# A two-layer graph attention kernel on one core: exponentials up to four pairs ahead where no scores are made, a denser change of layers with two more staging buffers, and layer 1's row work spread over more steps

## The chip, the cores and the metric

One core of a Trainium2 chip runs the whole program. The metric is the device time of one execution in microseconds (us), the median of several runs on the same chip. The engines run their own queues side by side and meet at semaphores: TensorE (PE: matmuls; PEld: its weight loads), VectorE (DVE), ScalarE (ACT), GpSimd (POOL), and SyncE (SP), which here only issues DMAs.

## The reference

4096 rows of 256 numbers pass two attention layers, each followed by an addition and a layer norm. All is float32. Cut to what matters:

```python
def _L0_gnn_ref(adj_matrix, x, masked_x, ...):
    lQ, lK, lV = masked_x @ Wlq, x @ Wlk, x @ Wlv + blv
    local_scores = where(adj_matrix, lQ @ lK.T * scale, -1e9)
    max_score = maximum(max(local_scores, axis=1), maximum(global_scores, es))
    le, ge, ee = exp(local_scores - max_score), exp(global_scores - max_score), exp(es - max_score)
    denom = sum(le, axis=-1) + ge + ee
    res = le / denom @ lV + ge / denom * gV + ee / denom * eV
    return maximum(res, masked_x)

def _L1_gnn_ref(neuron_states, adjacency, Wq, Wk, Wv):
    q, k, v = (neuron_states @ W.T for W in (Wq, Wk, Wv))
    scores = where(adjacency.T, q @ k.T, -1e30)
    return where(adjacency.T, softmax(scores, axis=1), 0.0) @ v

x = _layernorm(x + _L0_gnn_ref(adj, x, L0_gnn_masked_x, ...))
x = _layernorm(x + _L1_gnn_ref(x, adj, L1_gnn_Wq, L1_gnn_Wk, L1_gnn_Wv))
```

## The kernel before

**Tiling.** A layer is cut into 8 blocks of 512 query rows (`BLOCKS`), a block into 16 pairs of 128-key chunks (`PAIRS`). Pair g runs from 0 to 255 (`TOTAL`) through both layers; layer 0 has 0 to 127 (`STEPS` is 128). Blocks 0 to 7 are layer 0, 8 to 15 layer 1. Each float32 operand is kept as a high half (rounded) and a low half (the rest), and a product is made of three matmuls: high x high, high x low, low x high. The high half is an activation on ScalarE (`L860` in the profile), the low half a subtraction on VectorE (`L1013`) or, for the probabilities, on GpSimd (`probs_low`, `L567`).

**A step.** All engines walk through steps t = -20 to 255. Step t holds the value product of pair t (TensorE, 24 matmuls into `ps_acc`: `L776` to `L778`) and then the scores of pair t + 20 (`LEAD`; 12 matmuls of 512 columns, `L618`). The pairs lie in 20 slots of SBUF in between. For pair t + 20 ScalarE makes the mask (`mask_pair`); in the next step VectorE adds it to both halves of the scores (`mask_scores`, `L1067`) and takes the running maximum (`L1083`). When a block's 16 pairs are there, its maximum goes through `max_transposes` (`L753`), a reduction and a copy that spreads it (`set_max`, `L1090`, `L1100`), and `max_broadcast` (`L759`) into a bank of PSUM. For pair t + 2 VectorE subtracts that maximum (`shift_scores`, `L1112`), ScalarE takes the exponential (`exp_pair`, `L907`) and the high half (`probs_high`), GpSimd the low half. `probs_hi` and the values' ring `vring` have three buffers (`RING`), so the high half of pair g waits for the value product of pair g - 3.

**Banks.** Scores and all other products but the value products rotate through three banks of PSUM (`SBANKS`). `free_bank` lets TensorE write the n-th filling when VectorE is done with number n - 3. The order of the fillings is written out by hand once more in `Banks`.

**Value-only steps.** Layer 1's scores need layer 1's keys, and these the finished rows of layer 0, so `scored_at` gives none for pairs 140 to 147 (`BETWEEN`): steps 120 to 127 hold value products only, as do the last twenty, 236 to 255. Between step 127 and step 128 stands a batch: 16 products with the value weights (`value_products`, one pair of key chunks each, stored to DRAM through `vring` by SP's `store_v`), the scores of the eight pairs of `BETWEEN`, the last group of keys, and block 8's maximum.

**Row work.** A finished block's accumulator is copied out by ScalarE (`acc_rows`) and passes VectorE's `epilogue`, one piece e in step 16(b+1) + e: for layer 0 weights, edge and global terms, product (`add_product`, `L1158`), maximum, addition, statistics; for layer 1 weights, product, statistics. GpSimd makes the inverse deviation (`inverse_std`), VectorE `set_shift` (`L1188`), ScalarE `norm` (`L931`), SP stores. Keys of layer 1 are made from the stored rows (`keys_at`: steps 96 to 104, 109, 125, and the last group in the batch). Rows for queries come at steps 16b - 25 (`rows_at`). The values of layer 0 are made in steps -19 to -4 (`values_at`).

The last block's maximum is taken out of turn: pairs 238 and 239 are both shifted in step 236, ahead of it. In code:

```python
                if p is not None and t != TOTAL - LEAD + 1:
                    shift_scores(p)
                if t == TOTAL - LEAD:
                    shift_scores(p + 1)
```

## Time and profile before

| | us |
|---|---|
| median of 3 runs | 1677.21 (1676.96 to 1677.96) |
| profiled execution | 1676.4 |
| its span, first to last instruction | 1674.6 |
| TensorE busy | 1628.3 |
| VectorE busy | 1199.1 |
| ScalarE busy | 894.9 |
| GpSimd busy | 671.9 |
| mean granted TensorE clock | 0.995 |

The profiled execution is 0.8 us under the median, and 1.8 us of it lie outside the span. Busy shares are averages over stretches that have different limits. A busy TensorE is one whose records overlap or touch; the clock of a stretch is 1.00 at 2.4 GHz, and a part of it at 1.2 GHz lowers it. Times in the rows count from the span's start.

### The profile page before, as it was taken

The numbers are of one execution on the slowest core, as the hardware profiler recorded it, in microseconds if no ns is written. First come the engines' busy times: TensorE is split into PE (matmuls) and PEld (weight loads), VectorE is DVE, ScalarE is ACT, GpSimd is POOL, SyncE is SP. The second block draws the span as 40 slices with busy tenths as digits, with TensorE's granted clock in tenths as the row PEclk, the third lists the DMA queues.
The fourth block names the chain that finished last, engine by engine and source line by source line (L and its number), as shares of the span: only waits on it lengthen the run. The fifth ranks groups of instructions, "written<-read, shape, count | busy, mean of one in ns | idle before, by whom it ended". The sixth has DMA issues, their size and how long they took to land.

```text
span 1674.6 us, 25813 instructions
## 1 busy us (share of the span) xinstructions
PE 1628.3 (97%) x10372; PEld 1470.1 (88%) x10372; DVE 1199.1 (72%) x1615; ACT 894.9 (53%) x987; POOL 671.9 (40%) x314
## 2 busy tenths in 40 slices
PE   7999999999999999999999899999999999999987
PEld 5888899898989999888898788989989898989987
DVE  4677688786877878788684776767767676767774
ACT  3335555555545555555555465555556555555554
POOL 4004344343444434344343053444444343444456
PEclk9999999999999999999999999999999999999999
DMA  8344354544445455454345643334434334334344
GB/s 259 122 133 139 108 140 132 159 138 145 132 128 152 133 145 152 138 161 144 132 132 170 218 125 116 125 114 133 127 120 127 121 116 130 122 114 138 121 141 150
DMA packets 179479, 232.31 MB, mean 139 GB/s; under 512 B 75040, under 2 KB 137888, under 8 KB 179360
## 3 DMA queue, kind: packets, MB, share of 16 engines
q1 hardware_dynamic: 179360, 230.66, 46.0%
q8 instruction: 82, 1.34, 0.3%
q14 instruction: 37, 0.30, 0.1%
HBM read 183.37 MB, written 30.47 MB: 128 GB/s over the span
## 4 chain that ended last, share of the span: by engine, by line
PE 87%; DVE 6%; ACT 3%; issue 2%; POOL 1%; DMA 1%; SPq 0%; POOLq 0%; DVEq 0%; ACTq 0%
PE ps_s L618 46%; PE ps_acc L776 13%; PE ps_acc L778 13%; PE ps_acc L777 13%; DVE slots L1112 1%; ACT slots L907 1%; DVE slots L1067 1%; POOL probs_lo L567 1%; ACT probs_hi L860 1%; DVE run L1083 1%; DVE keys_lo L1013 1%; DVE accs L1158 1%; PE ps_s L753 0%; DVE q_split L1013 0%; DMA xslab<-in_x_dram 0%
## 5 line engine op out<-in xcount | busy, mean ns | idle before, releaser
L567 POOL TENSOR_TENSOR probs_lo<-slots,probs_hi 128x1024 fp32r<-128x1024 f32 x256 | 632.6, 2473 | 950.3 <-ACT probs_hi L860 950.2
L618 PE MATMUL ps_s<-q_split,keys_hi 128*128 128x512 f32 x2048 | 644.0, 396 | 9.8 <-DVE keys_lo L1013 5.0
L907 ACT ACTIVATE slots<-slots 128x1024 f32<-128x1024 f32 x256 | 271.7, 1061 | 614.0 <-DVE slots L1112 614.0
L776 PE MATMUL ps_acc<-vring,probs_hi 128*128 128x258 f32 x2048 | 584.7, 285 | 10.3 <-POOL probs_lo L567 5.7
L778 PE MATMUL ps_acc<-vring,probs_lo 128*128 128x258 f32 x2048 | 581.6, 284 | 0.0
L777 PE MATMUL ps_acc<-vring,probs_hi 128*128 128x256 f32 x2048 | 579.5, 283 | 0.0
L1067 DVE TENSOR_TENSOR slots<-ps_s,mask 128x512 f32<-128x512 f32 x512 | 350.2, 689 | 277.5 <-PE ps_s L618 274.4
L618 PEld LDWEIGHTS ps_s<-q_split,keys_hi 128*128 128x128 f32 x2048 | 366.2, 188 | 87.2 <-DVE q_split L1013 10.1
L776 PEld LDWEIGHTS ps_acc<-vring,probs_hi 128*128 128x128 f32 x2048 | 387.8, 189 | 21.6 <-issue 12.5
L618 PE MATMUL ps_s<-q_split,keys_lo 128*128 128x512 f32 x1024 | 403.1, 394 | 0.0
L777 PEld LDWEIGHTS ps_acc<-vring,probs_hi 128*128 128x128 f32 x2048 | 391.6, 191 | 10.3
L778 PEld LDWEIGHTS ps_acc<-vring,probs_lo 128*128 128x128 f32 x2048 | 390.2, 191 | 0.0
L1112 DVE TENSOR_TENSOR slots<-slots,ps_s 128x1024 f32<-128x1024 f32 x256 | 308.7, 1210 | 12.0 <-PE ps_s L759 11.4
L1083 DVE TENSOR_TENSOR run<-run,slots 128x1024 f32<-128x1024 f32 x224 | 294.7, 1316 | 1.1
L860 ACT ACTIVATE probs_hi<-slots 128x1024 fp32r<-128x1024 f32 x256 | 271.6, 1061 | 11.7 <-PE ps_acc L778 3.7
L860 ACT ACTIVATE mask<-adj 128x1024 bf16<-128x1024 uint8 x256 | 266.8, 1044 | 3.2 <-DVE slots L1067 3.1
L618 PEld LDWEIGHTS ps_s<-q_split,keys_lo 128*128 128x128 f32 x1024 | 192.3, 188 | 43.9
L1013 DVE TENSOR_TENSOR q_split<-ps_s,q_split 128x512 fp32r<-128x512 f32 x48 | 30.9, 685 | 66.2 <-ACT q_split L860 66.2
L860 ACT ACTIVATE vring<-ps_s 128x512 fp32r<-128x512 f32 x32 | 19.1, 599 | 60.0 <-PE ps_s L618 54.1
L618 PE MATMUL ps_s<-w_v,keys_hi 128*128 128x256 f32 x256 | 47.7, 285 | 0.9 <-DVE vring L1013 0.6
L618 PEld LDWEIGHTS ps_s<-w_v,keys_hi 128*128 128x128 f32 x256 | 40.0, 189 | 3.8 <-DVE slots L1067 1.6
L860 ACT ACTIVATE q_split<-ps_s 128x512 fp32r<-128x512 f32 x48 | 26.0, 593 | 31.6 <-PE ps_s L618 31.6
(117 smaller groups left out, 696.1 us busy)
## 6 DMA issues: line engine op xcount, KB each, us to landing
vring<-v_kept SPq DMA_DIRECT2D x256, 514.0 KB, 3.5
v_kept<-vring SPq DMA_DIRECT2D x32, 514.0 KB, 3.8
adj<-in_adj_dram SPq DMA_DIRECT2D x64, 256.0 KB, 3.9
rows_max<-in_L_gnn_masked_x_dram SPq DMA_DIRECT2D x16, 512.0 KB, 5.9
xslab<-in_x_dram SPq DMA_DIRECT2D x8, 512.0 KB, 8.3
e_kept<-ebuf SPq DMA_DIRECT2D x8, 512.0 KB, 3.7
ebuf<-e_kept SPq DMA_DIRECT2D x8, 512.0 KB, 5.0
x_rows<-accs SPq DMA_DIRECT2D x8, 512.0 KB, 6.5
```

Of the source, the lines that this page charges most:

```text
L567: nc.gpsimd.tensor_tensor(probs_lo[:, g % SLOTS], pair_slot(g), f32(probs_hi[:, g % RING]), ALU.subtract).then_inc(p_lo, 1)
L618: last = nc.tensor.matmul(dst, lhs(i, h), rhs(j, h), start=n == 0, stop=n == len(terms) - 1)
L776: nc.tensor.matmul(acc[:, j, 0:W], hi, v[:, 0:W], start=first, stop=False, skip_group_check=True)
L777: nc.tensor.matmul(acc[:, j, 0:D], hi, v[:, W:ROW], start=False, stop=False, skip_group_check=True)
L778: return nc.tensor.matmul(acc[:, j, 0:W], lo, v[:, 0:W], start=False, stop=final, skip_group_check=True)
L860: return nc.scalar.activation(dst, src, ACT.Copy, **kw)
L907: nc.scalar.activation(pair_slot(g), pair_slot(g), ACT.Exp).then_inc(exped, 1)
L1013: return nc.vector.tensor_tensor(dst, src, f32(hi_half), ALU.subtract)
L1067: nc.vector.tensor_tensor(slots[:, g % SLOTS, par * QB:(par + 1) * QB], bank(n), mask[:, g % 2, par], ALU.add).then_inc(bank_done, 1)
L1083: nc.vector.tensor_tensor(run[:], run[:], pair_slot(g), ALU.max).then_inc(run_step, 1)
L1112: nc.vector.tensor_tensor(s, s, by, ALU.subtract).then_inc(shifted, 1)
L1158: ins = nc.vector.scalar_tensor_tensor(out=accs[:, j, 0:D], in0=accs[:, j, 0:D], scalar=rden[:, j:j + 1], in1=tile_of(plus, j), op0=ALU.mu ...
```

## The change

The change does six things, all of them to order and timing; the arithmetic stays.

- `shifted_at` is no longer t + 2 for all. `shift_steps` writes a table `SHIFTS`: at two places a step of blocks 7 and 14 shifts and exponentiates two pairs instead of one (`DOUBLE`), so from then on they are up to four pairs ahead; the last block starts in step 238 as before and takes two pairs at two places. The high and low halves stay at t + 2 (`split_at`). Block 14 is wholly shifted by step 235, so nothing is shifted in 236.
- ScalarE splits keys and rows ahead of `probs_high` in a step that has scores; exponentials of later pairs come behind it.
- The values of layer 0 are made two steps later, and in a step behind rows, edges, queries and the maximum's transposes. Keys group 5 of layer 1 moves from step 109 to 111.
- In the batch twelve value products come in a row, then the first two pairs' scores; two staging buffers in free slots of SBUF join `vring`'s three; a store's load waits for its own buffers alone. Transposes and broadcast of block 8's maximum come one pair earlier.
- Layer 1's `add_product` becomes `add_product_of`, one tile of four a step; what follows it moves three steps back (statistics, `inverse_std`, `norm`, the store).
- GpSimd does a step's low half before its `inverse_std`.

```diff
+def split_at(step):
     g = step + 2
     return g if 0 <= g < TOTAL and g not in (STEPS, STEPS + 1) else None
+def shift_steps():
+    steps = {}
+    for b in range(2 * BLOCKS):
+        g, step = b * PAIRS, b * PAIRS - 2
+        if b == BLOCKS:
+            g, step = STEPS + 2, STEPS
+        elif b == 2 * BLOCKS - 1:
+            step = TOTAL - LEAD + 2
+        n = 0
+        while g < (b + 1) * PAIRS:
+            count = 2 if n in DOUBLE.get(b, ()) else 1
+            steps[step] = tuple(range(g, g + count))
+            g, step, n = g + count, step + 1, n + 1
+    return steps
+DOUBLE = {BLOCKS - 1: (3, 6), 2 * BLOCKS - 2: (3, 6), 2 * BLOCKS - 1: (1, 3)}
...
-    return {STEPS - 19: (1, 5), STEPS - 3: (1, 6)}.get(step)
+    return {STEPS - 17: (1, 5), STEPS - 3: (1, 6)}.get(step)
-    return step + 19 if 0 <= step + 19 < PAIRS else None
+    return step + 17 if 0 <= step + 17 < PAIRS else None
...
-            return (layer * STEPS + i) % RING
+            if layer == 0:
+                return (i + 2) % RING
+            return (0, 1, 2, 3, 4, 0, 1, 2, 3, 4, 0, 1, 4, 2, 0, 1)[i]
...
# ScalarE, step(t)
-                g = shifted_at(t)
+                early = scored_at(t) is not None
+                g = split_at(t)
+                for p in shifted_at(t):
+                    if p == g:
+                        exp_pair(p)
+                if early:
+                    if keys_at(t):
+                        keys_high(*keys_at(t))
+                    if rows_at(t):
+                        rows_high(rows_at(t))
                 if g is not None:
-                    exp_pair(g)
                     probs_high(g)
+                for p in shifted_at(t):
+                    if p != g:
+                        exp_pair(p)
...
# TensorE, the batch
             for i in range(12):
                 value_products(1, i)
-                if i in (5, 8):
-                    scores(BETWEEN[i // 8])
+            scores(BETWEEN[0])
+            scores(BETWEEN[1])
             key_products(1, BLOCKS - 1)
...
+            max_transposes(BLOCKS)
             scores(BETWEEN[4])
-            max_transposes(BLOCKS)
+            max_broadcast(BLOCKS)
             scores(BETWEEN[5])
-            max_broadcast(BLOCKS)
...
# VectorE, epilogue of layer 1
-                    elif e == 2:
-                        add_product(b)
-                    elif e == 3:
+                    elif 2 <= e < 2 + QT:
+                        add_product_of(b, e - 2)
+                    elif e == 6:
                         row_stats(b)
-                    elif e == 4:
+                    elif e == 7:
                         row_aggr(b)
-                    elif e == 6:
+                    elif e == 9:
                         set_shift(b)
```

ScalarE's order in steps 97 and 98, before. `slots<-slots` is the exponential, `probs_hi` the high half of the probabilities, `keys_hi` that of a group of keys:

```order
L860 ACTIVATE mask<-adj_57 128x1024
L907 ACTIVATE slots<-slots 128x1024
L860 ACTIVATE probs_hi<-slots 128x1024
L860 ACTIVATE keys_hi<-ps_s 128x512 x2
L860 ACTIVATE mask<-adj_57 128x1024
```

And in the change:

```order
L905 ACTIVATE mask<-adj_57 128x1024
L954 ACTIVATE slots<-slots 128x1024
L905 ACTIVATE keys_hi<-ps_s 128x512 x2
L905 ACTIVATE probs_hi<-slots 128x1024
L905 ACTIVATE mask<-adj_57 128x1024
```

The two activations of the keys stand one place earlier.

ScalarE from the queries of step 122 to the end of the value-only steps at the change of layers, before (`q_split` are the queries, `accs<-accs,shift,rstd` is the norm):

```order
L860 ACTIVATE q_split<-ps_s 128x512 x2
L907 ACTIVATE slots<-slots 128x1024
L860 ACTIVATE probs_hi<-slots 128x1024
L931 ACTIVATE accs<-accs,shift,rstd 128x256 x4
L907 ACTIVATE slots<-slots 128x1024
L860 ACTIVATE probs_hi<-slots 128x1024
L907 ACTIVATE slots<-slots 128x1024
L860 ACTIVATE probs_hi<-slots 128x1024
L860 ACTIVATE keys_hi<-ps_s 128x512 x2
```

And in the change:

```order
L905 ACTIVATE q_split<-ps_s 128x512 x2
L905 ACTIVATE probs_hi<-slots 128x1024
L954 ACTIVATE slots<-slots 128x1024
L978 ACTIVATE accs<-accs,shift,rstd 128x256 x4
L905 ACTIVATE probs_hi<-slots 128x1024 x2
L905 ACTIVATE keys_hi<-ps_s 128x512 x2
```

One exponential stands behind the queries, where there were three.

VectorE from the last block's maximum to the row products of block 14, before (`run_one` is the end of the running maximum, `max_rows` its spread copy, `accs<-accs,rden,rows_max` the row product):

```order
L1086 TENSOR_TENSOR run_one<-run 128x512
L1112 TENSOR_TENSOR slots<-slots,ps_s 128x1024 x2
L1090 TENSOR_REDUCE row_max<-ps_s 128x4
L1100 COPY max_rows<-row_max 128x512
L1112 TENSOR_TENSOR slots<-slots,ps_s 128x1024 x4
L1131 TENSOR_SCALAR den<-accs 128x4
L1133 RECIPROCAL rden<-den 128x4
L1112 TENSOR_TENSOR slots<-slots,ps_s 128x1024
L1158 SCALAR_TENSOR_TENSOR accs<-accs,rden,rows_max 128x256 x4
L1112 TENSOR_TENSOR slots<-slots,ps_s 128x1024
```

And in the change:

```order
L1148 TENSOR_TENSOR run_one<-run 128x512
L1152 TENSOR_REDUCE row_max<-ps_s 128x4
L1162 COPY max_rows<-row_max 128x512
L1174 TENSOR_TENSOR slots<-slots,ps_s 128x1024 x6
L1193 TENSOR_SCALAR den<-accs 128x4
L1195 RECIPROCAL rden<-den 128x4
L1174 TENSOR_TENSOR slots<-slots,ps_s 128x1024
L1222 SCALAR_TENSOR_TENSOR accs<-accs,rden,rows_max 128x256
L1174 TENSOR_TENSOR slots<-slots,ps_s 128x1024
L1222 SCALAR_TENSOR_TENSOR accs<-accs,rden,rows_max 128x256
```

The two shifts between the maximum and its reduction are gone, and one row product stands between two shifts where four did.

## Rows read from the trace of the kernel before

**Rows 1.** Busy time in six stretches: us, engines (instructions), clock, DMA share, GB/s.

```profile
core 0: us, PE busy (x) PEld busy (x) DVE busy (x) ACT busy (x) POOL busy (x), PEclk, DMA share, GB/s
0.00:132.60 132.60, 117.21 (x660) 99.23 (x660) 84.03 (x134) 48.55 (x72) 19.08 (x21) 1.00 0.58 174
132.60:140.20 7.60, 4.63 (x26) 4.50 (x26) 6.47 (x5) 6.49 (x7) 7.30 (x3) 0.78 0.22 62
...
728.60:828.40 99.80, 95.61 (x609) 84.94 (x608) 76.52 (x105) 53.53 (x63) 36.67 (x17) 1.00 0.47 144
...
879.20:911.00 31.80, 28.81 (x213) 27.89 (x212) 11.51 (x17) 16.53 (x20) 16.51 (x9) 0.95 0.55 176
911.00:965.50 54.50, 48.86 (x306) 42.60 (x304) 41.35 (x70) 24.51 (x36) 3.62 (x3) 1.00 0.60 209
...
1602.20:1666.80 64.60, 58.58 (x466) 57.45 (x465) 38.08 (x44) 39.79 (x42) 45.37 (x22) 0.97 0.49 156
```

**Rows 2.** Timeline of PE, a usual step: start, length, line, operation, count.

```profile
154.23 0.28 PE L776 MATMUL ps_acc<-vring,probs_hi 128*128 128x258 f32 x1
...
157.11 0.63 PE L618 MATMUL ps_s<-q_split,keys_hi 128*128 128x512 f32 x2
...
159.88 0.29 PE L776 MATMUL ps_acc<-vring,probs_hi 128*128 128x258 f32 x1
```

**Rows 3.** Timeline of PE at value product 0; in brackets idle before, releaser.

```profile
135.73 0.36 PE L776 MATMUL ps_acc<-vring,probs_hi 128*128 128x258 f32 x1 [2.97 <-issue]
```

**Rows 4.** Timelines at steps 23, 100 and 109, in this order.

```profile
280.80 0.74 PE L618 MATMUL ps_s<-q_split,keys_hi 128*128 128x512 f32 x2 [0.17 <-DVE q_split L1013]
...
758.99 1.06 ACT L860 ACTIVATE keys_hi<-ps_s 128x512 fp32r<-128x512 f32 x2
...
759.60 1.29 DVE L1013 TENSOR_TENSOR keys_lo<-ps_s,keys_hi 128x512 fp32r<-128x512 f32 x2 [1.56 <-ACT keys_hi L860]
...
760.34 0.72 PE L618 MATMUL ps_s<-q_split,keys_hi 128*128 128x512 f32 x2 [1.02 <-DVE keys_lo L1013]
...
820.87 0.73 PE L618 MATMUL ps_s<-q_split,keys_hi 128*128 128x512 f32 x2 [2.10 <-DVE keys_lo L1013]
```

**Rows 5.** Timelines in the value-only steps at the change of layers.

```profile
895.14 1.06 ACT L907 ACTIVATE slots<-slots 128x1024 f32<-128x1024 f32 x1 [2.07 <-DVE slots L1112]
...
899.87 0.36 PE L776 MATMUL ps_acc<-vring,probs_hi 128*128 128x258 f32 x1 [2.12 <-POOL probs_lo L567]
```

**Rows 6.** Timelines in the batch.

```profile
921.12 1.66 DVE L1158 SCALAR_TENSOR_TENSOR accs<-accs,rden,ebuf 128x256 f32<-128x256 f32 x4
...
940.45 0.77 PE L643 MATMUL ps_s<-ident,accs 128*128 128x128 f32 x5 [2.65 <-ACT accs L931]
```

**Rows 7.** Timelines of PE and DVE in the last value-only steps.

```profile
1602.19 2.34 DVE L1112 TENSOR_TENSOR slots<-slots,ps_s 128x1024 f32<-128x1024 f32 x2
...
1604.68 1.08 PE L753 MATMUL ps_s<-ident,run_one 128*128 128x128 f32 x4 [2.27 <-DVE slots L1112]
...
1616.59 0.36 PE L776 MATMUL ps_acc<-vring,probs_hi 128*128 128x258 f32 x1 [0.78 <-ACT accs L860]
...
1619.81 7.45 DVE L1158 SCALAR_TENSOR_TENSOR accs<-accs,rden,rows_max 128x256 f32<-128x256 f32 x4
...
1633.17 0.36 PE L776 MATMUL ps_acc<-vring,probs_hi 128*128 128x258 f32 x1 [1.88 <-POOL probs_lo L567]
...
1636.79 2.36 DVE L1188 SCALAR_TENSOR_TENSOR shift<-mean_var,rstd 128x4 f32<-128x4 f32 x1 [3.44 <-POOL rstd L575]
...
1649.12 0.36 PE L776 MATMUL ps_acc<-vring,probs_hi 128*128 128x258 f32 x1 [0.86 <-POOL probs_lo L567]
```

**Rows 8.** The page's costliest groups: busy, mean ns of one | idle before, releaser.

```profile
L567 POOL TENSOR_TENSOR probs_lo<-slots,probs_hi 128x1024 fp32r<-128x1024 f32 x256 | 632.6, 2473 | 950.3 <-ACT probs_hi L860 950.2
...
L1067 DVE TENSOR_TENSOR slots<-ps_s,mask 128x512 f32<-128x512 f32 x512 | 350.2, 689 | 277.5 <-PE ps_s L618 274.4
```

**Rows 9.** One line's instructions, the running maximum: ns min/median/max.

```profile
L1083 DVE TENSOR_TENSOR run<-run,slots x224: 1206/1218/3418, 40.6 to 1600.3; 128x1024 f32<-128x1024 f32 x112
```

**Rows 10.** The page's DMA issues: KB each, us to landing.

```profile
v_kept<-vring SPq DMA_DIRECT2D x32, 514.0 KB, 3.8
```

More of the change, by code:

```diff
@@ L136, in __init__ @@
                 self.halves("queries", queries_at(step))
+            if values_at(step) is not None:
+                self.add("values", 0, values_at(step))
             if scored_at(step) is not None:
@@ L369, in stored, with last_stored @@
             return mine.index((layer, i)) + 1
+        def last_stored(layer, k):
+            return max(stored(layer, i) for i in range(PAIRS) if staged(layer, i) == k)
         def block_rows(t, b):
@@ L604, in _ @@
                 step(t)
+            staging_set()
             inverse_std(BLOCKS - 1)
```

134 lines of the change are left out of this document (75 added, 59 removed).

## The prediction, made before the change was run

> **What bounds the kernel now.** I first read busy time by stretch [rows 1]. TensorE is busy for 1628.3 of the 1674.6 us of the span. The six stretches shown hold 37.2 of the 46.3 us in which it is not, and 7.8 more stand behind the last matmul, which the change leaves alone. So time can come only from these: 15.4 us idle before 132.6, 3.0 at the first value product, 4.2 of the 99.8 us in which layer 1's keys are made, 3.0 in the value-only steps at the change of layers, 5.6 in the batch of layer 1's values, 6.0 in the last value-only steps. Three of the rows also show a clock below 1.00: 7.60 x (1 - 0.78) = 1.7 us lost, 31.8 x (1 - 0.95) = 1.6, 64.6 x (1 - 0.97) = 1.9. Those are short drops from 2.4 to 1.2 GHz right behind a wait.
>
> Then the step [rows 2]: a value product starts at 154.23, its scores at 157.11, the next value product at 159.88, so 2.88 + 2.77 = 5.65 us; a step without scores is 2.88. One value matmul starts each 0.12 us, so a product with the value weights (12 matmuls of 256 columns) takes 1.43. A score matmul starts 2.77/12 = 0.23 us after the one before but its record lasts 0.39. So a wait that the trace prints as idle costs 0.16 more, and about 0.1 for the restart (0.73 for the first two matmuls, where 0.62 is usual).
>
> **The change part by part.** Nothing is taken from or added to TensorE; only waits can change, and each is priced where it stands.
>
> (a) *Value products two steps later at the start.* Value product 0 waits 2.97 us [rows 3] at the end of the chain maximum, broadcast, shift, exponential, high half, low half. That chain hangs on the broadcast in step -2. One value product of weights now stands behind the broadcast and one between the transposes and it, where both stood ahead. The chain is as long as before, the cover 1.43 longer: -1.4, gap 1.7. Each stretch of [rows 1] whose clock is below 1.00 holds a wait of over 2.1 us ([rows 3, 5, 7]), and the one with a 2.10 us wait [rows 4] has 1.00. Behind 1.7 us I expect no drop: -1.7. Further up, rows and edges no longer wait behind values; of the 15.4 us [rows 1] I estimate -1.0 (bounds 0 and -3).
>
> (b) *Keys and rows split before the high half of the probabilities.* ScalarE makes the high half of the probabilities first and only then, at 758.99, the keys' [rows 4], though they lay ready; VectorE follows at 759.60, and the second half of the scores, which needs that bank of three, starts at 760.34 after 1.02 idle. One activation of 1.06 (the length of the one in [rows 5]) earlier, the wait is 0.0 to 0.2. The same holds for the rows of blocks 2 to 7: 0.17 idle + 0.27 = 0.44, six times, -2.6. In the keys' stretch: 4.19 idle + 6 x 0.27 = 5.8, of which 2.10 + 0.27 is the key group at 820.87, behind the maximum of the same step; it moves two steps on, where no maximum is. I leave 0.6: -5.2. The high half comes 1.1 to 1.9 us later for it; the low half then ends some 8 us into a step and is wanted 11.3 us after the step's start, so that costs nothing. Without this cover it would cost those 1.9.
>
> (c) *Exponentials four pairs ahead, change of layers.* Before, exp(125) waited for a shift queued behind the query split, at 895.14 [rows 5], and value product 125 waited 2.12. Now the shifts of 124 to 127 are done before the queries arrive. I follow it on the old clock: from 879.2, three products and the queries (2.77) end at 890.6, ScalarE's two copies at 891.9, high(125) at 893.0, GpSimd's low(125) at 895.4, wanted at 896.4; then exp(127), the norm (an estimate of two activations, 2.1) and high(126) end at 897.2, low(126) at 899.6, wanted at 900.2; low(127) at 902.1, wanted at 903.0. No wait is left, so 2.99 idle, 0.5 of restarts and 1.6 of clock go: -5.1. Margins are 0.6 to 1.0 us.
>
> (d) *The dense batch.* The waits sum to 5.64 idle + 1.3 = 6.9; the largest, 2.65, is keys 7 waiting for the norm [rows 6], which now comes one value earlier, with no scores between. But VectorE becomes the limit: twelve low halves at 0.61 net (two in 1.29, [rows 4]), and row pieces (three of 1.66, as the one at 921.12, two of 1.2, then 1.4, 0.8, 0.4 and 0.2) are 17.6 us against 12 x 1.43 = 17.2 on TensorE, and VectorE starts 2 us late; the three banks take up 1.3. I get 2.1 of waits from value 5 to value 9, and 0.3 at the scores: left 2.4, -4.5. Bounds: all of it stays (0), or none (-6.9).
>
> (e) *The last value-only steps* [rows 7]. Before: 2.27 idle at the transposes, because two shifts (2.34, at 1602.19) stand between the maximum and them; 0.78 at pair 240 for ScalarE's copy of the accumulator; 1.88 behind four row products of 7.45 us; 0.86 behind a shift of the rows that took 2.36. Now no shift stands ahead of the transposes (left 0.3), and the drop of the clock goes. The copy of the maxima still meets a subtraction of GpSimd: left 0.5. Pair 240 gets worse: exp(242), 1.06, now stands ahead of the copy, so 1.65 instead of 0.94. The row products, one a step, delay no shift that is due within three steps: the 1.88 goes. The last wait stays: the rows' statistics now reach GpSimd behind low(250), the shift of the rows waits for low(251) to end, and exp(254), norm and high(253) are late by it: 1.0. Before 8.8 in all (6.02 idle, 1.9 clock, the rest restarts), left 3.5: -5.3.
>
> (f) *Costs that the trace shows only in part.* With exponentials ahead, ScalarE makes high(t+2) at the step's start, so GpSimd's subtraction (2.47 us, [rows 8]) runs from 1.3 to 3.8 us into the step, and VectorE's running maximum is due at 2.0. That maximum takes 1.22 us by the median and 3.42 at most [rows 9]. Cost: nothing if VectorE catches up, as with 5.65 a step it can where no rows are due; at most (2.5 - 1.2) x 7 = 9 us in steps 113 to 119, less some 4.7 us by which VectorE may lag before a bank is missed (three banks give it one step of 5.65, less a masking of 0.69 and the signals). I put 2.0 between these ends, nearer nothing, as two steps of three have room. The Trainium skill, SBUF — State Buffer, "Who interferes with whom", says that a VectorE instruction with two SBUF inputs blocks with a GpSimd instruction that reads SBUF, for its whole length; the trace agrees (four row products took 7.45 us here [rows 7] beside GpSimd, and 1.66 us in the batch [rows 6], where it is idle). The rule alone, a collision in every step ahead, would give the first rival's time.
>
> Sum: 1.4 + 1.7 + 1.0 + 2.6 + 5.2 + 5.1 + 4.5 + 5.3 - 2.0 = 24.8 us. The profiled execution took 1676.4 us (span 1674.6), 0.8 under the median 1677.2. 1677.2 - 24.8 = **1652.4 us**.
>
> **The rivals.**
> *VectorE falls behind (1659 us).* Maxima and row products both land under GpSimd: a step of 1.38 (two maskings of 0.69, [rows 8]) + 1.21 (half of 2.34 and its overlap, [rows 7]) + 2.5 + 1.66 = 6.75 against 5.65 leaves it 7.7 behind after 7 steps, 3 beyond what banks cover; in block 14 four tiles of 2.0 make 7.1 a step, 5.8 behind, 1 beyond; and the shifts for the last steps come late again, costing the 1.9 that (e) saves. With (d)'s gain down by 3 this is about 7 worse (1 + 1 + 1.9 + 3). For it: the collisions in [rows 7]. Against: GpSimd works 2.5 of 5.65 us, and a late maximum meets it no more.
> *The stores bound the batch (1656).* Twelve values in a row ask for 514 KB [rows 10] each 1.43 us, 368 GB/s, where the stretch had 209 [rows 1]. At 260 GB/s a store takes 2.0 us; after five free buffers seven stores slip by 0.6 each, 4 us. Against: VectorE's own pace is 1.9 us a value in the first eight.
> *Slower (above 1681).* The phase of GpSimd's work moves in all blocks of layer 0, not only where exponentials run ahead, so that seven maxima a block, in the steps with row work, take 2.5: 1.1 x 7 = 7.7 a block, six blocks 46, and 21 slower in all, 1699. It decides from a loss of 4.1 us a block on. Against: there shift, exponential and high half keep their order except in the one step with rows.
> *It does not take hold (1676).* The high halves stay three buffers ahead, and could be what held the value-only steps. Against: at 895.14 it was the exponential that waited.
>
> **How the numbers follow.** Forecast 0.74, VectorE behind 0.12, stores 0.08, no effect 0.03, slower 0.03. The forecast's own range, from the bounds of (a), (d), (f) taken partly together, is 1647 to 1657; with both milder rivals it is 1646 to 1661, which leaves out under 2 in 10. A measurement of this kernel tells 0.2% (3.4 us) from nothing: faster 0.95, same 0.02, slower 0.03.
>
> **What would show it.** Idle at the first value product 1.5, clock 1.00 in all stretches; idle of the 99.8 us stretch under 1; value-only steps 120 to 127 together 26.7 us, not 31.8; first vprod to keys 7 about 25 us, not 29.4; the copy of the accumulator at pair 240 one activation late; a last wait near 1.0 at pair 253; run maxima of 2.5 in steps 113 to 127 and 225 to 236. I am wrong if scores wait for VectorE in steps 113 to 119, if activations of values wait for stores, or if a new wait stands in layer 0's steady part.

## The result, and the profile after

The changed kernel took 1659.26 us by the median (1656.31 to 1659.95) against 1677.59 us of the kernel before on the same chip: 0.989 of it, 95% interval 0.9878 to 0.9902. That is 18.3 us less, where 24.8 were forecast. Run again beside the last experiments it took 1657.83 us (1656.06 to 1659.13), 0.9886 of before (0.9871 to 0.9901). The profiled execution took 1659.4 us, 1657.7 of them span, 16.9 less than before's span of 1674.6.

Busy time in seven stretches of the kernel after, cut at the same value products as [rows 1] (the fourth, steps 112 to 120, is new), in the same columns:

```profile
core 0: us, PE busy (x) PEld busy (x) DVE busy (x) ACT busy (x) POOL busy (x), PEclk, DMA share, GB/s
0.00:132.30 132.30, 115.59 (x649) 97.56 (x649) 81.84 (x131) 48.97 (x72) 19.98 (x21) 1.00 0.54 164
132.30:137.80 5.50, 5.50 (x34) 4.98 (x35) 5.50 (x7) 3.21 (x4) 2.08 (x2) 1.00 0.64 191
723.90:826.20 102.30, 100.33 (x646) 90.39 (x645) 83.62 (x109) 58.45 (x70) 41.95 (x19) 1.00 0.48 148
826.20:872.40 46.20, 45.39 (x289) 41.01 (x288) 44.59 (x51) 26.58 (x27) 21.23 (x9) 1.00 0.39 119
872.40:904.20 31.80, 28.70 (x214) 27.73 (x213) 11.30 (x21) 13.31 (x18) 15.56 (x8) 0.95 0.53 177
904.20:954.10 49.90, 48.59 (x307) 43.06 (x306) 40.92 (x70) 24.53 (x36) 4.69 (x5) 1.00 0.65 228
1590.40:1655.00 64.60, 56.97 (x467) 56.01 (x465) 39.67 (x57) 36.02 (x39) 45.14 (x27) 0.99 0.49 160
```

Two things stand out. The batch shrank from 54.5 to 49.9 us. The value-only steps at the change of layers take 31.8 us as before, with the same 0.95 of clock, though the lead of the exponentials is in. What TensorE waited for in the kernel after, from its timeline (start, length, operation, in brackets the idle time before and the releaser), answering to [rows 3, 4, 5, 7]:

```profile
132.28 0.51 PE L663 MATMUL ps_s<-q_split,keys_hi 128*128 128x512 f32 x1 [0.80 <-DVE vring L1071]
741.81 0.72 PE L663 MATMUL ps_s<-q_split,keys_hi 128*128 128x512 f32 x2 [0.42 <-DVE keys_lo L1071]
755.82 0.73 PE L663 MATMUL ps_s<-q_split,keys_hi 128*128 128x512 f32 x2 [1.53 <-DVE keys_lo L1071]
842.70 0.51 PE L663 MATMUL ps_s<-q_split,keys_hi 128*128 128x512 f32 x1 [0.81 <-DVE slots L1129]
893.84 0.36 PE L821 MATMUL ps_acc<-vring,probs_hi 128*128 128x258 f32 x1 [0.24 <-POOL probs_lo L611]
899.82 0.58 PE L821 MATMUL ps_acc<-vring,probs_hi 128*128 128x258 f32 x1 [2.87 <-DMA vring<-v_kept]
1591.05 0.44 PE L798 MATMUL ps_s<-ident,run_one 128*128 128x128 f32 x2 [0.37 <-DVE run_one L1148]
1602.38 0.36 PE L821 MATMUL ps_acc<-vring,probs_hi 128*128 128x258 f32 x1 [1.30 <-ACT accs L905]
1640.84 0.35 PE L821 MATMUL ps_acc<-vring,probs_hi 128*128 128x258 f32 x1 [0.65 <-POOL probs_lo L611]
```

The wait of 2.97 us at value product 0 [rows 3] is gone; one of 0.80 stands at the scores just ahead of it. The exponentials' wait of 2.12 us [rows 5] is down to 0.24. In its place value product 127 waits 2.87 us for something that appears nowhere in the prediction: the load of its own tile. Measured from one product's start to another's, by stretch:

| stretch | before | after | forecast | got |
|---|---|---|---|---|
| up to value product 1 | 143.0 | 140.8 | -4.1 | -2.1 |
| value products 1 to 96 (row steps) | 585.6 | 583.1 | -2.6 | -2.5 |
| 96 to 112 (layer 1's keys) | 105.5 | 102.3 | -5.2 | -3.2 |
| 112 to 120 | 45.1 | 46.2 | +2.0 | +1.1 |
| 120 to the batch | 31.8 | 31.8 | -5.1 | -0.1 |
| the batch | 54.5 | 49.9 | -4.5 | -4.6 |
| value product 128 to 236 | 633.9 | 633.6 | 0 | -0.3 |
| value product 236 to the last matmul | 67.0 | 61.8 | -5.3 | -5.2 |

The last column is taken before rounding.

### The profile page after: what moved, and what is told of

Read it like the earlier page. It is cut to its first block, busy times and chain, and to the rows that moved or that the text cites. A ratio compares the mean times of both kernels' runs of the same rounds, so it can differ in the third digit from the quotient of the medians.

```text
span 1657.7 us, 25788 instructions
## 1 busy us (share of the span) xinstructions
PE 1623.2 (98%) x10372; PEld 1468.7 (89%) x10372; DVE 1217.2 (73%) x1615; ACT 892.0 (54%) x987; POOL 672.1 (41%) x316
## 4 chain that ended last, share of the span: by engine, by line
PE 91%; DVE 5%; issue 1%; ACT 1%; DMA 1%; POOL 1%; SPq 0%; POOLq 0%; DVEq 0%; ACTq 0%
PE ps_s L663 47%; PE ps_acc L821 14%; PE ps_acc L823 14%; PE ps_acc L822 14%; DVE slots L1129 1%; DVE run L1145 1%; PE ps_s L688 1%; DVE slots L1174 1%; DMA vring<-v_kept 0%; DVE keys_lo L1071 0%; DVE ebuf L1201 0%; PE ps_s L798 0%; POOL probs_lo L611 0%; DMA xslab<-in_x_dram 0%; PE ps_s L804 0%
## 5 line engine op out<-in xcount | busy, mean ns | idle before, releaser
L821 PE MATMUL ps_acc<-vring,probs_hi 128*128 128x258 f32 x2048 | 583.1, 285 | 5.1 <-DMA vring<-v_kept 2.9
L1145 DVE TENSOR_TENSOR run<-run,slots 128x1024 f32<-128x1024 f32 x224 | 303.8, 1356 | 1.2
```

The costliest lines, as they stand in the source:

```text
L821: nc.tensor.matmul(acc[:, j, 0:W], hi, v[:, 0:W], start=first, stop=False, skip_group_check=True)
L1145: nc.vector.tensor_tensor(run[:], run[:], pair_slot(g), ALU.max).then_inc(run_step, 1)
```

## The experiments

All start from the changed kernel. Since a median here moves by 1 to 2 us with things that none of the edits touch (shown below by the repeat), each is read first from its stretch.

**The loads ahead of values 127.** In the kernel after, the load that product 127 waits for stands in SyncE's queue behind four others. SyncE's timeline there (start, length, source line, transfer):

```profile
886.97 0.32 SPq L473 DMA_DIRECT2D vring<-v_kept  x1
887.39 1.11 SPq L483 DMA_DIRECT2D ebuf<-e_kept  x1
888.62 0.39 SPq L486 DMA_DIRECT2D rows_max<-in_L_gnn_masked_x_dram  x1
890.29 0.37 SPq L494 DMA_DIRECT2D x_rows<-accs  x1
890.70 0.51 SPq L534 DMA_DIRECT2D last_rows<-in_x_dram  x1
891.56 1.31 SPq L473 DMA_DIRECT2D vring<-v_kept  x1
892.92 0.50 SPq L537 DMA_DIRECT2D w_v<-w_kept  x1
```

The edit puts the last block's two row loads and `last_rows` behind it:

```diff
-                if b is not None:
+                if b is not None and b != BLOCKS - 1:
                     load_epilogue(b)
...
-                if t == STEPS - 4:
-                    sp.wait_ge(pv_mm, STEPS - 5)
-                    sp.dma_start(last_rows[:], block_rows(x, BLOCKS - 1)).then_inc(in_res, 16)
                 if t == STEPS - 1:
                     sp.dma_start(... w_v2 ...)
+                    load_epilogue(BLOCKS - 1)
+                    sp.dma_start(last_rows[:], block_rows(x, BLOCKS - 1)).then_inc(in_res, 16)
```

> SyncE issues the three loads for the row work of block 7 (the edge rows, masked_x and x, 512 KB each) behind the load of values 127 and the value weights instead of ahead of them. Theory A: the 3.02 us wait at value product 127 of the change is its load landing behind those three in the DMA engines; then it goes to under 0.5 us, the drop of the clock to 1.2 GHz behind it goes too, and the median falls by 4.5 to 5 us to about 1654.5. Rival B: the load is late because SyncE issues it late, at 891.56 us behind the store that waits for the norm; that store stays ahead of it here, so 2 to 3 us of wait and the drop stay and the median is 1658 to 1660.

Measured: 1653.91 us (1653.26 to 1655.5), 0.9864 of before (0.9849 to 0.9878). Busy time from value product 120 to the batch:

```profile
872.90:900.20 27.30, 27.06 (x214) 26.31 (x213) 11.26 (x21) 13.26 (x18) 15.51 (x8) 1.00 0.60 189
```

27.3 us instead of 31.8, at a clock of 1.00 and with 0.24 us not busy. The load itself, as the trace gives one line's instructions in a window (count, length in ns, start, and time to landing). In the kernel before:

```profile
L436 SPq DMA_DIRECT2D vring<-v_kept x1: 1007/1007/1007, 900.2 to 900.2; - x1
...
DMA to landing us min/median/max: 7.4/7.4/7.4
```

In the kernel after:

```profile
L473 SPq DMA_DIRECT2D vring<-v_kept x1: 1309/1309/1309, 891.6 to 891.6; - x1
...
DMA to landing us min/median/max: 8.2/8.2/8.2
```

With the three loads moved:

```profile
L473 SPq DMA_DIRECT2D vring<-v_kept x1: 496/496/496, 891.2 to 891.2; - x1
...
DMA to landing us min/median/max: 4.6/4.6/4.6
```

Before, the load was issued at 900.2, landed at 907.7 and was used at 908.1: it was already within 0.5 us of being the bound, hidden only by the waits for the exponentials. It landed at 899.8 in the kernel after, just when the product started, and at 895.8 with three loads less ahead of it. Counted from the start of value product 120, so that the kernels can be compared: issued at 21.0, landed at 28.5, used at 28.9 before; 19.2, 27.4, 27.4 in the kernel after; 18.3, 22.9, 24.4 with the loads moved. Of the 4.5 us by which it lands earlier in the last, 3.6 are its time to landing and 0.9 its issue. Theory A holds, and rival B has at most the 0.9.

**Two pairs ahead at the change of layers.** The doubled steps of block 7 undone:

```diff
-DOUBLE = {BLOCKS - 1: (3, 6), 2 * BLOCKS - 2: (3, 6), 2 * BLOCKS - 1: (1, 3)}
+DOUBLE = {2 * BLOCKS - 2: (3, 6), 2 * BLOCKS - 1: (1, 3)}
```

> Block 7's exponentials stay two pairs ahead, as before the change; all else is the change. Theory A: four pairs ahead takes 3.3 us of waits for GpSimd out of the value-only steps 120 to 127, but the load of values 127 gives 3.0 back; here the waits of about 1.0 at step 122 and 2.1 at step 125 return, the load is no longer what is late, and the 0.98 us wait of step 114 goes: the median is within 1.5 us of the change, 1658 to 1660.5. Rival B: the look-ahead itself was worth its 5 us and the load's wait comes from somewhere else; then the median is 1663 to 1665.

Measured: 1657.51 us (1656.18 to 1658.03), 0.9883 (0.9868 to 0.9897). Theory A by its waits; the median is 0.5 us under its range. Value products 122 and 125 wait again (1.04 and 2.29 us from start to start), 127 does not, and the stretch is 31.8 us once more; steps 112 to 120 fall to 45.1. So with the load where it is, the exponentials four ahead win nothing in this pair of executions and cost 1.1 us in the steps in which they run up their lead. That the two stretches are equal is in part chance: both hold a fall of the clock, which does not always come. In the ten kernels here that have both the lead and the old queue the stretch took 28.8 to 32.2 us, 30.7 on average, so the lead wins there about what it costs, as far as one execution without it tells. As product 127 waits for nothing here, moving the loads as well could not shorten this stretch; with the lead it did, by 4.5 us. That the two pay only together is worked out from these two runs, not run.

**The doubled steps elsewhere.** `DOUBLE[BLOCKS - 1]` set to `(2, 7)`.

> The two double shifts of block 7 stand in steps 112 and 117, where VectorE has little or no row work, instead of 113 and 116. Theory A: in step 113 the four edge products, 6.00 us instead of 1.67, fell beside two subtractions of GpSimd because of the second shift ahead of them, and the scores of step 114 waited 0.98 us for VectorE; here they take under 4.5 us and that wait is under 0.2: median 1658.3, 1 us less than the change. Rival B: they meet GpSimd's subtractions wherever the double shift stands, since the high half comes at the start of each step once exponentials are ahead; then the wait stays at 0.7 to 1.2 us somewhere in steps 113 to 119, median 1659.3.

Measured: 1655.56 us (1654.64 to 1657.07), 0.9873 (0.9858 to 0.9888), span 1652.9. The 1.1 us of steps 112 to 120 is gone (45.1), as theory A says, but the total is 2.7 us below what it gave, and that of the profiled execution (1654.64) 3.7. Of these 3.7, 1.7 lie at product 127 (the stretch is 30.1 and not 31.8: its wait was 2.71 us from start to start, and the clock did not fall behind it), and 1.9 at value product 0, which started at 133.3 and not at 135.2. Neither belongs to the edit. VectorE and GpSimd in step 113 of the changed kernel, from the timeline:

```profile
836.04 6.00 DVE L1201 SCALAR_TENSOR_TENSOR ebuf<-ebuf,dot_w,blv_bc 128x256 f32<-128x256 f32 x4
...
836.13 2.68 POOL L611 TENSOR_TENSOR probs_lo<-slots,probs_hi 128x1024 fp32r<-128x1024 f32 x1 [3.27 <-ACT probs_hi L905]
839.20 2.57 POOL L611 TENSOR_TENSOR probs_lo<-slots,probs_hi 128x1024 fp32r<-128x1024 f32 x1 [0.38 <-ACT probs_hi L905]
```

VectorE in the same step with the doubled steps moved:

```profile
834.99 1.66 DVE L1201 SCALAR_TENSOR_TENSOR ebuf<-ebuf,dot_w,blv_bc 128x256 f32<-128x256 f32 x4
```

The first subtraction of GpSimd behind this starts at 836.86 (and the one before ended at 833.99), so these products meet none. Four small products take 6.00 us beside two subtractions of GpSimd and 1.66 beside none; the masking of the next scores (842.70 above) is late by it.

**GpSimd's subtraction left out.** A fill with zeros in its place; the low half of the probabilities is missing from the output.

```diff
-                nc.gpsimd.tensor_tensor(probs_lo[:, g % SLOTS], pair_slot(g), f32(probs_hi[:, g % RING]), ALU.subtract
-                                        ).then_inc(p_lo, 1)
+                nc.gpsimd.memset(f32(probs_lo[:, g % SLOTS]), 0.0).then_inc(p_lo, 1)
```

> The changed kernel with GpSimd's subtraction (the low half of the probabilities) replaced by a fill with zeros; the output lacks the share of the low halves. Theory A (VectorE's small products take three times as long where they stand beside GpSimd's subtraction): the four products of step 113 take 1.7 us instead of 6.0 and those of step 98 2.2 instead of 3.8, the waits of 0.98 at scores 114, 0.58 and 1.70 at scores 98 and 100 go, steps 96 to 112 take 100.0 us and 112 to 120 45.1, and the total falls by some 3.4 us to 1656. Theory B (VectorE's queue alone is late, GpSimd has no part in it): the three waits stay at 0.98, 0.58 and 1.70 and the total at 1659.3. In both the wait of 3.0 at value product 127 stays, since it is for a load.

Measured: 1652.29 us (1651.3 to 1654.46), 0.9855 (0.984 to 0.987). The waits at 741.81, 755.82 and 842.70 are gone; steps 96 to 112 take 99.6 us, 112 to 120 take 45.1; the waits at 893.84, 1591.05 and 1640.84 are gone too, and the one at value product 127 is 3.05 from start to start, unchanged. Theory A, but its total of 1656 was 3.7 us too high: it left out the tail, which is 1.6 shorter too, and value product 0 started 1.7 earlier than in the changed kernel, which is none of the edit's doing (see the repeat below). The products of step 98 in the changed kernel, and GpSimd's subtraction, from the timeline:

```profile
742.27 3.82 DVE L1208 SCALAR_TENSOR_TENSOR ebuf<-gv_bc,dot_w,ebuf 128x256 f32<-128x256 f32 x4
...
742.54 2.47 POOL L611 TENSOR_TENSOR probs_lo<-slots,probs_hi 128x1024 fp32r<-128x1024 f32 x1 [3.12 <-ACT probs_hi L905]
```

The same place with the fill:

```profile
739.74 1.66 DVE L1207 SCALAR_TENSOR_TENSOR ebuf<-gv_bc,dot_w,ebuf 128x256 f32<-128x256 f32 x4
...
739.99 0.95 POOL L611 MEMSET probs_lo<- 128x1024 f32 x1 [6.00 <-ACT probs_hi L904]
```

The fill lies wholly inside VectorE's 1.66 us and costs it nothing; it writes and reads nothing. The Trainium skill, SBUF — State Buffer, "Who interferes with whom", says the same of a GpSimd instruction that only writes: it does not block VectorE's second input. The fill is also 1.5 us shorter than the subtraction, so part of the gain at 893.84 and 1640.84 (products that waited for the low half itself) is GpSimd's own time and not the collision's.

**ScalarE's old order.** In steps with scores, keys and rows are rounded after the probabilities again.

```diff
-                early = scored_at(t) is not None
+                early = False
...
                 if keys_at(t) and not early:
                     keys_high(*keys_at(t))
+                if rows_at(t) and not early:
+                    rows_high(rows_at(t))
```

> The changed kernel with ScalarE's old order in the steps that also round keys or rows: the probabilities first, then the high halves of keys and rows. Theory A (the order moves GpSimd's subtraction onto VectorE's row products in step 98, and that costs the change 2.3 us of what it wins): the six steps with rows cost 0.42 us more each, 2.5 in all before value 96, and the waits of 0.58 and 1.70 at scores 98 and 100 go, so the total stands within 0.5 us of the changed kernel, at 1659.5, with the stretch of steps 96 to 112 at 100.0 to 102.3 unless key group 5's wait of 2.4 returns. Theory B (VectorE is late there because of the number of its own instructions): the waits of 98 and 100 stay and the time is 1661.8, with steps 96 to 112 at 102.3 or more.

Measured: 1662.75 us (1662.36 to 1663.93), 0.9918 (0.9902 to 0.9935). Value products 1 to 96 take 585.7 instead of 583.1, the 2.6 of (b). Steps 96 to 112 take 104.6 instead of 102.3: the waits at scores 98 and 100 stay at 0.53 and 1.21 (before: 0.51 and 1.19 from start to start) and others of 0.56 and, at key group 5, 1.30 stand there again. So B is nearer, but for another reason than it gives: at score 100 there is a wait by either order, behind ScalarE's late rounding in the old one and behind VectorE's slowed products in the new one, which turned 1.19 into 1.70 instead of into nothing.

**Key group 5 in its old step.** `STEPS - 17` back to `STEPS - 19`.

> The changed kernel with key group 5 at step 109 again instead of 111, all else kept. Theory A (the move of the group is what removed its wait of 2.4 us): a wait of 1.5 to 2.5 us stands again in steps 109 to 112, steps 96 to 112 take 104.0 to 104.7 us instead of 102.3, the total 1661. Theory B (ScalarE's new order alone removed it, by rounding the keys ahead of the probabilities): steps 96 to 112 stay at 102.3 and the total at 1659.3.

Measured: 1662.57 us (1662.12 to 1663.82), 0.9916 (0.9901 to 0.9931). Theory A, with a larger size: steps 96 to 112 take 106.9 us, 4.6 more than with the move and 1.4 more than before the change. VectorE and TensorE there, from the timeline:

```profile
812.11 0.43 DVE L1162 COPY max_rows<-row_max 128x512 f32<-128x512 f32 x1
812.45 2.33 DVE L1165 TENSOR_TENSOR dot_diff<-dots,row_max 128x8 f32<-128x8 f32 x1
814.70 1.27 DVE L1071 TENSOR_TENSOR keys_lo<-ps_s,keys_hi 128x512 fp32r<-128x512 f32 x2
...
815.43 0.73 PE L663 MATMUL ps_s<-q_split,keys_hi 128*128 128x512 f32 x2 [2.90 <-DVE keys_lo L1071]
```

An operation on 128x8 elements takes 2.33 us, where its shortest takes 0.15, the scores wait 2.90, and TensorE's clock reads 0.71 and 0.72 in the two windows of 3 us behind. Of the 4.6 us, 3.1 are that wait from start to start and 1.5 the fall of the clock. The wait before the change was 2.3 by the same count, with no fall, so the new order on ScalarE makes this one wait 0.8 longer; whether the whole stretch loses by the order alone hangs on the fall (106.9 with it, 105.3 without, 105.5 before). Order and move together win 3.2.

**Three staging buffers again** for layer 1's values, the two extra ones unused.

```diff
-            return (0, 1, 2, 3, 4, 0, 1, 2, 3, 4, 0, 1, 4, 2, 0, 1)[i]
+            return (i + 1) % RING
...
-                if g == BETWEEN[3]:
-                    dve.wait_ge(out_v[3], 16 * last_stored(1, 3))
-                elif g == BETWEEN[6]:
-                    dve.wait_ge(out_v[4], 16 * last_stored(1, 4))
```

> The value products of layer 1 go through the ring's three buffers in turn; the two staging buffers are not used, the order stays. Theory A: VectorE's row pieces set the pace of the batch (1.9 us a value over the first nine), and a buffer comes back 6 us after its product, so with three buffers ScalarE waits for stores where VectorE is quick, in values 7 to 12: the batch takes 1.5 to 4 us longer than in the change, median 1661 to 1663. Rival B: stores never bound it, even with three buffers, since three products take 4.3 to 6 us: under 0.7 us longer, median 1659.5.

Measured: 1660.75 us (1658.74 to 1661.31), 0.9904 (0.9888 to 0.9921). The batch takes 53.3 us instead of 49.9: theory A, with a median 0.25 us under its range. One value product waits 2.07 us, behind ScalarE, which waits for a store (timeline of both):

```profile
913.86 0.60 ACT L905 ACTIVATE vring<-ps_s 128x512 fp32r<-128x512 f32 x1 [3.78 <-DMA v_kept<-vring]
...
915.33 0.47 PE L663 MATMUL ps_s<-w_v,keys_hi 128*128 128x256 f32 x2 [2.07 <-DVE vring L1071]
```

So 3.4 of the 4.6 us of (d) hang on the two buffers. The median shows less, 1.5 to 2.9 us above the two of the changed kernel; the rest is within what moves from one execution to the next. In the profiled execution, the fastest of the four (1658.74), product 127 waited 1.77 and not 3.02, and the clock did not fall.

**Four tiles of a row end at once**, as before, the rest of the change kept.

```diff
-                    elif 2 <= e < 2 + QT:
-                        add_product_of(b, e - 2)
+                    elif e == 2:
+                        for j in range(QT):
+                            add_product_of(b, j)
```

> The changed kernel with all four tiles of an L1 row end added in one step, as before, and all else of the change kept. Theory A (one tile a step is what took the row end's 7.45 us of VectorE out from under the exponentials and maxima of the tail): a wait of some 1.9 us stands again in the tail between value products 240 and 253, the stretch from value product 236 to the last matmul is 63.5 to 64 us instead of 61.8, and the total 1661.2. Theory B (the exponentials up to four ahead give the row end its time whatever its size): the tail stays at 61.8 and the total at 1659.3.

Measured: 1655.59 us (1654.54 to 1657.65), 0.9875 (0.986 to 0.9889). The tail is 61.8 us as in the repeat: theory B. VectorE does spend the time, and TensorE does not ask for it. VectorE's timeline in the tail:

```profile
1600.09 4.84 DVE L1222 SCALAR_TENSOR_TENSOR accs<-accs,rden,rows_max 128x256 f32<-128x256 f32 x4
1604.85 2.34 DVE L1174 TENSOR_TENSOR slots<-slots,ps_s 128x1024 f32<-128x1024 f32 x2
```

The total is lower than the changed kernel's only through what lies outside the edit: value product 0 at 133.2, a wait of 1.43 us at product 127, no fall of the clock.

**The last block two pairs ahead**, block 14's doubled steps kept.

```diff
-        elif b == 2 * BLOCKS - 1:
-            step = TOTAL - LEAD + 2
...
-DOUBLE = {BLOCKS - 1: (3, 6), 2 * BLOCKS - 2: (3, 6), 2 * BLOCKS - 1: (1, 3)}
+DOUBLE = {BLOCKS - 1: (3, 6), 2 * BLOCKS - 2: (3, 6)}
```

> The changed kernel with the last block's exponentials starting in their old step (238) and without its two doubled steps, so that they run two pairs ahead and not up to six; block 14's doubled steps and the later row end are kept. Theory A (the lead is what the tail gained by): waits of 0.8 to 2 us stand again at several of value products 240 to 255, the stretch from value product 236 to the last matmul is 65.5 to 67 us instead of 61.8, the total 1663 to 1664. Theory B (the later row end is what gained, as it leaves VectorE's queue free for maxima and shifts): the stretch stays below 63 and the total below 1660.5.

Measured: 1659.8 us (1658.8 to 1660.24), 0.9897 (0.9881 to 0.9914). Between the two: the tail is 63.4 us, outside both theories, though the total is theory B's. The wait at pair 240 is shorter (0.78, as no exponential stands ahead of the copy), the one at the last maximum's transposes is as in the changed kernel, and two stand at the end, in TensorE's timeline:

```profile
1589.66 0.33 PE L796 MATMUL ps_s<-ident,run_one 128*128 128x128 f32 x1 [0.34 <-DVE run_one L1146]
...
1637.06 0.36 PE L819 MATMUL ps_acc<-vring,probs_hi 128*128 128x258 f32 x1 [1.64 <-POOL probs_lo L609]
...
1641.10 0.36 PE L819 MATMUL ps_acc<-vring,probs_hi 128*128 128x258 f32 x1 [0.92 <-POOL probs_lo L609]
```

The last block's lead is worth 1.6 of the 5.2 us. The other 3.6 come from block 14's doubled steps or from the later row end, and neither was undone alone. Where they lie speaks for the doubled steps: at the transposes the wait is 0.34 here and was 2.27 before [rows 7], with a fall of the clock behind it, and the two shifts that stood ahead of them are gone because block 14 is wholly shifted by step 235.

**Layer 0's values two steps earlier**, `step + 19` for `step + 17`.

> The changed kernel with layer 0's value tiles two steps earlier in the lead, as before (step plus 19 instead of 17), and its new place within a step kept. Theory A (the move by two steps took the wait of value product 0, 3.0 us, and the drop of the clock behind it away, and brought the waits of 0.8 to 1.0 at 73.5, 82.4 and 95.8 us): these three waits go and the one at value product 0 returns, by 2 to 3 us; from value product 0 to 1 it takes 7.3 instead of 5.6, and value product 1 starts 1 to 2.2 us later than in the changed kernel, counted from the first step's scores. Theory B (the three waits and the missing one have to do with the order inside a step alone): the start is that of the changed kernel, and the total 1659.3.

Measured: 1657.21 us (1655.1 to 1657.72), 0.988 (0.9866 to 0.9895). Theory B, for the most part. Value product 0 waits 0.69 and not 2.97 (in the changed kernel a wait of 0.80 stands just ahead of it instead), product 1 starts at 140.1, and the waits of 0.83 to 0.98 at the edge rows stay, only shifted. Since a step's place inside the start is the same from the first query product on, I count from there: 126.0 us to value product 1 before, 123.2 in the changed kernel, 122.9 here. The new place of the values within a step, behind edges and queries, made the gain of 2.8; the move by two steps did nothing, or cost 0.3.

**The changed kernel again.**

> The changed kernel itself once more. The wait at value product 127 has been 3.0, 2.3, 2.7, 1.8, 2.6, 3.1 and 1.4 us in seven kernels that leave the queue ahead of that load alone, and the drop of the clock came after some of these waits and not after others; value product 0 has started anywhere from 133.2 to 135.9 us. Theory A (what a load has ahead of it in the queue is fixed, but its landing and the clock's phase are not): this run's wait at 127 lies anywhere from 1.4 to 3.1 us, and its median of time within 2 us of 1659.3 on either side, so differences under 2 us between two of these kernels are read by stretches alone. Theory B (the waits differ because the kernels do): the wait is 3.0 again with the drop behind it, value product 0 stands at 135.2 and the time is 1659.3 within 0.5.

Measured: 1657.83 us (1656.06 to 1659.13), span 1654.2: theory A. TensorE's timeline at value product 127:

```profile
897.78 0.39 PE L821 MATMUL ps_acc<-vring,probs_hi 128*128 128x258 f32 x1 [2.20 <-DMA vring<-v_kept]
```

The load took 7.6 us and not 8.2, the clock stayed at 1.00, the stretch was 29.7 us instead of 31.8, and value product 0 stood at 133.9 instead of 135.2. These account for 3.3 of the 3.4 us between two executions of one program. One of the waits in the expectation is misread: the 2.3 is the wait at value product 125 of the kernel with two pairs ahead, whose product 127 does not wait.

**Loads and doubled steps moved together.**

> The changed kernel with two edits together: the two loads that stand ahead of the load of values 127 in SyncE's queue are put behind it, and the second doubled step of block 7's exponentials is moved one step later, the first one step earlier. Theory A (both costs are separate and each is read from its own stretch): steps 112 to 120 take 45.1 us instead of 46.2, the value-only stretch from value product 120 to the batch 27.3 instead of 31.75, no wait at value product 127, and 1653.0 to 1653.8 us in all, 5.5 below the changed kernel. Theory B (the loads alone made the difference; moving the doubled steps only happened to miss a drop of the clock): the stretch of steps 112 to 120 stays at 46.2 and the time is that of the kernel with the loads moved alone, 1653.9.

Measured: 1652.62 us (1652.29 to 1653.76), 0.9857 of before (0.9842 to 0.9871), span 1650.7. Both stretches give what theory A says, 45.1 and 27.3 us (busy time by stretch, columns as above):

```profile
824.80:869.90 45.10, 45.10 (x289) 41.09 (x288) 44.21 (x56) 26.79 (x27) 22.88 (x10) 1.00 0.39 123
869.90:897.20 27.30, 27.06 (x213) 26.30 (x212) 9.78 (x17) 13.13 (x17) 15.20 (x8) 1.00 0.58 188
```

The median is 0.4 us under theory A's range. This is the fastest version that computes all of the reference: 24.4 us under the kernel before (1676.99 on its chip), 1.3 under the kernel with the loads moved alone (the intervals of the two overlap; the stretch of steps 112 to 120 shows 1.1).

## Why the prediction came out as it did

Direction, places and most sizes held; the gain was 18.3 us against 24.8. The time lies outside the forecast's own range of 1647 to 1657 and inside the wider one, 1646 to 1661, which was drawn for two rivals. It is also the number of the rival in which VectorE falls behind (1659), and that is chance: the batch and the tail, where that rival put most of its loss, gave what the forecast said. In the profiled spans the gain was 16.9, so 7.9 are to be found, and the table finds them: 5.0 in (c), 2.0 in (b), 2.0 in (a), less 0.9 in (f) and 0.3 in the steady blocks; the rest is rounding. Two of the signs set down in advance came out against the forecast: the clock is not 1.00 in all stretches, and scores did wait for VectorE in steps 113 to 119 (0.81 us at 842.70).

- **(a)** A gain of 2.1, or 2.8 counted from the first query product; the other 0.7 lies ahead of that product, and no experiment went after it. Of the three terms, the clock gave 1.6 (forecast 1.7), the wait 2.2 (2.97 at value product 0 became 0.80 just ahead of it; forecast 1.4), and further up, where 1.0 was to be won, 0.9 was lost. That last term had the wrong sign. The new order puts waits of 0.8 to 1.0 at 73.5, 82.4 and 95.8 us, where the edge rows now stand ahead of the values, and takes away only two of that kind (0.69 and 0.54 idle, at scores that waited for values). The reason for the main term was wrong as well: I credited the two steps of cover, and undoing them changes nothing. What counted is the order within a step.
- **(b)** The rows' 2.6 were exact (2.5; 2.6 when undone). In the keys' stretch I let the wait at score 100 fall to 0.0 to 0.2, by taking out its last cause. A second one was close behind: with the high half later, GpSimd's subtraction moved onto VectorE's row products, 3.82 us for what takes 1.66 alone. This is the collision that (f) priced for the maxima of steps 113 to 119, in a step where I had not looked for it. With GpSimd's reads gone the stretch takes 99.6 us, a gain of 5.9 against the forecast of 5.2. The move of key group 5 was right, and is worth more than its wait of before, 2.3 us from start to start: without it that wait is 3.1, with a fall of the clock behind it.
- **(c)** This step failed. I followed exponential, high half and low half of each pair to the product and found margins of 0.6 to 1.0 us; that chain held, with one wait of 0.24. I did not follow the load of the tile. It landed at 907.7 for a product at 908.1, so the removed waits of 1.04 and 2.28 us were its cover: 28.5 us behind the start of value product 120, where the exponentials now let the product start at 24.4. Its issue and landing moved up by only 1.9 and 1.1. The load took the place of the exponentials, in this execution with a fall of the clock behind it too. Moving three loads behind it gives the stretch 27.3 us, where the prediction's test named 26.7.
- **(d)** 4.6 for 4.5. Waits are left at values 5, 6 and 9 (0.18, 0.53 and 0.24 us idle, all for VectorE), in the place worked out. The rival of the stores is what happens with three buffers (3.4 us back), and does not with five.
- **(e)** 5.2 for 5.3, with the waits left where they were named (0.37, 1.30, 0.65 idle, for 0.3, about 1.5 and 1.0). But the row products one a step, to which I gave the 1.88 us, do nothing: with the exponentials ahead, four at once cost nothing either. The size was right and one of its causes was not.
- **(f)** 1.1 for 2.0. The running maxima did meet GpSimd's subtractions: in steps 113 to 119 they take 1.68 us on average (1.22 before), in steps 225 to 236 1.84, not the 2.5 that the prediction named. No wait of TensorE hangs on them; the one wait there stands behind the four row products of 6.00 us in step 113, where two pairs are shifted. The longest maximum of these steps, and the page's mean over all 224 (1316 ns before), in the columns of [rows 8]:

```profile
860.51 3.21 DVE L1145 TENSOR_TENSOR run<-run,slots 128x1024 f32<-128x1024 f32 x1
...
L1145 DVE TENSOR_TENSOR run<-run,slots 128x1024 f32<-128x1024 f32 x224 | 303.8, 1356 | 1.2
```

The rival in which VectorE falls behind was half right: from 832.0 us on VectorE has no idle time up to the value-only steps, where before it stood idle in each of these steps, so it did run late through all seven. But only one of them has both two shifts and row products, and after the wait behind it the scores did not wait for VectorE again.

Open: why the load of values 127 lands after 6.6 to 8.5 us in kernels with the same queue, and what decides whether the clock falls behind its wait.

## What to carry to other kernels

When a wait is taken away, everything that was due during it needs a new margin, and that means every input of the instruction: list the operand loads with their issue and landing beside the compute chain, since one with 0.5 us in hand is the next bound. An edit that moves one engine's work in time also moves it under another's; here, look for each operation of VectorE that GpSimd's subtraction can meet in the steps next to the edit, small ones first, as one of 0.15 us took 2.33. Undo each part of a change alone before crediting it: here two parts with a reason of their own (the two steps of cover, one tile a step) were worth nothing, and a third (the lead at the change of layers) paid only once three loads were out of its way.

## What the runs showed of the hardware

**The fall of the clock does not follow from a wait's length.** The prediction took a wait of over 2.1 us as the sign. Its own rows speak against it: the batch holds a wait of 2.65 us [rows 6] at a clock of 1.00 [rows 1]. At value product 127 the clock stayed at full speed behind waits, from start to start, of 1.43, 1.77, 2.36 and 2.71 us, and fell to 1.2 GHz behind 2.01, 2.57, 2.62, 3.02, 3.05 and 3.29 us. The work ahead of the wait was the same in all ten, but for one wait of 0.24 us that the kernel with the fill does not have. The kernel after, in windows of 3 us across the wait:

```profile
894.00:897.00 3.00, 2.95 (x24) 2.75 (x23) 1.12 (x2) 0.29 (x1) 2.07 (x1) 1.00 1.06 388
897.00:900.00 3.00, 0.18 (x1) 0.18 (x2) 0.00 (x0) 0.00 (x0) 0.00 (x0) 0.92 0.57 230
900.00:903.00 3.00, 3.00 (x15) 3.00 (x16) 0.00 (x0) 0.00 (x0) 0.00 (x0) 0.51 0.02 7
903.00:906.00 3.00, 3.00 (x27) 3.00 (x27) 0.45 (x3) 1.30 (x3) 0.14 (x2) 1.00 0.00 0
```

15 matmuls in 3 us where 27 stand in the next window, 1.4 us lost, and full speed again. A fall costs 1.4 to 1.6 us at this place, and it comes or not in one and the same program (it came in the first profiled execution of the changed kernel and not in the second).

**The start is not fixed.** In kernels with an unchanged start, value product 0 began anywhere from 133.2 to 135.9 us. Together with the fall of the clock that is more than most single edits here bring, so stretches decide and medians only confirm.

**What a subtraction of GpSimd costs VectorE does not go by the size of the instruction it meets.** 128x8 elements took 2.33 us beside one and 0.15 otherwise; four products of 128x256 took 3.82 beside one subtraction and 6.00 beside two, 1.66 beside none or beside a fill.
